# First attention in float32 as a pipeline by batch, adapters in float32, second attention's end on two bank pairs

**Profile.** How to read it: one execution, slowest core, us unless ns; L and a number is a source line. 1 busy time by engine, 2 the same in 40 slices (tenths; PEclk the granted TensorE clock), 3 DMA queues, 4 the chain that set the end, 5 groups by cost and what they waited for, 6 DMA issues and landing times.

```text
span 580.1 us, 7054 instructions
## 1 busy us (share of the span) xinstructions
PE 427.4 (74%) x2676; PEld 338.2 (58%) x2676; DVE 374.7 (65%) x698; ACT 210.8 (36%) x321; POOL 166.4 (29%) x178
## 2 busy tenths in 40 slices
PE   3647767965899987998999999977489982001276
PEld 2446756433555545866989989866368872000165
DVE  4376776447478894524544545467846668999965
ACT  3212211222577654324454444424245534111021
POOL 1040100039656520022122221102422205855300
PEclk9678986555599998977999999997779995555557
DMA  7500001001212110010111111010000000000002
GB/s 259 169 0 2 0 1 73 1 0 36 75 39 75 57 57 0 19 37 22 51 47 46 55 36 37 1 49 35 28 27 28 1 0 0 0 1 1 0 2 72
DMA packets 11992, 20.88 MB, mean 36 GB/s; under 512 B 1866, under 2 KB 6198, under 8 KB 11830
## 3 DMA queue, kind: packets, MB, share of 16 engines
q1 hardware_dynamic: 11958, 20.43, 10.7%
HBM read 19.31 MB, written 1.05 MB: 35 GB/s over the span
## 4 chain that ended last, share of the span: by engine, by line
PE 58%; DVE 25%; ACT 4%; POOL 4%; issue 4%; DMA 2%; SPq 1%; DVEq 0%; ACTq 0%; POOLq 0%
PE banks L1018 11%; PE banks L1019 11%; PE banks L1020 11%; PE banks L986 3%; PE banks L122 3%; PE banks L124 2%; PE banks L123 2%; DVE xn_all L182 2%; PE banks L702 2%; DVE stats L171 2%; PE banks L217 2%; DVE xt_lo L231 2%; DVE arena_f L835 2%; PE banks L704 2%; POOL rstd L195 2%
## 5 line engine op out<-in xcount | busy, mean ns | idle before, releaser
L1018 PE MATMUL banks<-arena_r 128*128 128x256 f32 x248 | 70.5, 284 | 1.4 <-DVE arena_f L1193 1.4
L1019 PE MATMUL banks<-arena_r 128*128 128x256 f32 x248 | 70.3, 283 | 0.0
L1020 PE MATMUL banks<-arena_r 128*128 128x256 f32 x248 | 70.2, 283 | 0.0
L1018 PE MATMUL banks<-xt_hi,arena_r 128*128 128x512 f32 x148 | 63.6, 430 | 8.2 <-DVE xt_lo L231 6.0
L1100 POOL TENSOR_TENSOR arena_r<-arena_f,arena_r 128x512 fp32r<-128x512 f32 x25 | 33.4, 1336 | 120.5 <-ACT arena_r L1116 120.5
L1182 DVE TENSOR_TENSOR arena_r<-arena_f,arena_r 128x1024 fp32r<-128x1024 f32 x25 | 35.1, 1404 | 50.5 <-ACT arena_r L1140 50.5
L1019 PE MATMUL banks<-xt_lo,arena_r 128*128 128x512 f32 x148 | 62.6, 423 | 0.0
L1020 PE MATMUL banks<-xt_hi,arena_r 128*128 128x512 f32 x148 | 61.7, 417 | 0.0
L193 POOL TENSOR_SCALAR veps<-mv 128x4 f32<-128x4 f32 (+2 forms) x17 | 3.9, 231 | 177.7 <-DVE mv L174 177.6
L835 DVE TENSOR_REDUCE arena_f<-banks 128x4 f32<-128x1024 f32 x32 | 38.6, 1216 | 17.4 <-PE banks L945 17.2
L1220 DVE TENSOR_TENSOR arena_f<-arena_f 128x1024 f32<-128x1024 f32 x22 | 27.0, 1225 | 35.4 <-ACT arena_f L1132 35.2
(11 more groups left out here) (242 smaller groups left out, 1008.0 us busy)
## 6 DMA issues: line engine op xcount, KB each, us to landing
arena_f<-in_l1f_w SPq DMA_DIRECT2D x25, 256.0 KB, 2.6
arena_f<-in_l1a_k SPq DMA_DIRECT2D x8, 512.0 KB, 3.6
arena_f<-in_l2f_w SPq DMA_DIRECT2D x6, 384.0 KB, 3.0
CT<-in_ctx_t SPq DMA_DIRECT2D x1, 1024.0 KB, 4.9
X<-in_x SPq DMA_DIRECT2D x2, 512.0 KB, 8.5
CN<-in_ctx SPq DMA_DIRECT2D x1, 1024.0 KB, 13.0
out_x<-X SPq DMA_DIRECT2D x2, 512.0 KB, 2.9
arena_f<-in_l0a_w SPq DMA_DIRECT2D x1, 768.0 KB, 8.3
```

What stands on the lines that cost most here:

```text
L1018: pe.matmul(out, ll, rh, start=start, stop=False, skip_group_check=True)
L1019: pe.matmul(out, lh, rl, start=False, stop=False, skip_group_check=True)
L1020: return pe.matmul(out, lh, rh, start=False, stop=stop, skip_group_check=True)
```

**Starting point.**

- time of the profiled execution: 582.21 us
- its span: 580.1 us
- PE busy: 427.4 us (74%), 2676 instructions
- PE weight loads: 338.2 us (58%)
- DVE busy: 374.7 us (65%)
- ACT busy: 210.8 us (36%)
- POOL busy: 166.4 us (29%)
- PE clock, granted, mean: 0.809 of full

**Reference program.**

```python
# first attention: query = layernorm(x), kv = context
q = query @ Wq.T
gate = sigmoid(query @ Wg.T + bg)
k, v = split(kv @ Wkv.T, 2)
q, k = feature(q), feature(k)            # x > 0: x + 1, else exp(x), per head
kv_summary = einsum('bhsd,bhse->bhde', k, v)
z = 1.0 / (einsum('bhld,bhd->bhl', q, k.sum(axis=-2))[..., None] + 1e-6)
attn = einsum('bhld,bhde->bhle', q, kv_summary) * z
out = attn * gate @ Wo.T                 # x = x + tanh(g) * out
# adapters: top 2 of 8 experts of rank 16 by x @ Wr, each x @ Wd, then @ Wu
```

**Patch.** The first attention keeps its operands in float32, with one matmul call where there were three, and no parts. Its work goes batch by batch: keys run four batches ahead, summaries three, and the output of a batch comes one turn after its attention. The feature map becomes min(exp(x), 1) + max(x, 0), with the exponential and the positive part on ScalarE. The gate is projected transposed, with its bias in the activation, and the attention is transposed before it is gated. The context is loaded in two halves. Both adapters project in float32 from one copy of the transposed rows. At the end of the second attention the last scores alternate between two bank pairs, and a piece of the next norm's scaling comes earlier on VectorE.

```diff
@@ -240,276 +240,280 @@
 def l0_attention(m, stage):
...
+    AHEAD, SUMMED = 4, 3
+    kv_bank = lambda b: m.bank[b % 2]
+    sum_bank = m.bank[2][:, :].rearrange("p (c n) -> p c n", c=KC)
+    num_bank = m.bank[3][:, :].rearrange("p (c n) -> p c n", c=KC)
+    xt_banks = m.banks2[2]
+    row_bank = lambda c: m.bank[4 + c]
+    attn_bank = m.bank[6][:, 0:D].rearrange("p (c n) -> p c n", c=KC)
+    out_bank = m.bank[7][:, 0:D]
...
     def scalar(act):
+        def keys(b):
+            act.wait_ge(kv_proj, b + 1)
+            after(act, k_ready, b - 1)
+            act.activation(k_exp[b % 2][:, :], kv_bank(b)[:, 0:D], ACT.Exp).then_inc(k_parts, 1)
+            act.activation(k_relu[b % 2][:, :], kv_bank(b)[:, 0:D], ACT.Relu).then_inc(k_parts, 1)
+            after(act, kv_sum, b - 1)
+            act.activation(v_one[b % 2][:, :, 0:P], kv_bank(b)[:, D:2 * D].rearrange("p (c n) -> p c n", c=KC), ACT.Copy).then_inc(v_ready, 1)
+
+        def rows(g):
+            act.wait_ge(xt_raw, g + 1)
+            act.activation(xt[g][:, :, :, :], xt_banks[:, :].rearrange("p (c j n) -> p c j n", c=KC, j=G), ACT.Copy).then_inc(xt_ready, 1)
+
+        def queries(g, c):
+            act.wait_ge(q_proj, KC * g + c + 1)
+            after(act, q_ready, KC * (g - 1) + c + 1)
+            act.activation(q_exp[:, c, :], row_bank(c)[:, :], ACT.Exp).then_inc(q_parts, 1)
+            act.activation(q_relu[:, c, :], row_bank(c)[:, :], ACT.Relu).then_inc(q_parts, 1)
+
+        def gates(g, c):
+            act.wait_ge(g_proj, KC * g + c + 1)
+            act.activation(g_tanh[g][:, c, :], row_bank(c)[:, :], ACT.Tanh, bias=half_bg[:, c:c + 1], scale=0.5).then_inc(g_ready, 1)
+
         act.wait_ge(m.const_in, 32)
         act.activation(m.tg[:, :], m.gates_raw[:, :], ACT.Tanh).then_inc(m.tg_ready, 1)
         keys(0)
+        keys(1)
+        keys(2)
+        rows(0)
+        keys(3)
+        queries(0, 0)
+        queries(0, 1)
+        act.wait_ge(bg_ready, 1)
+        gates(0, 0)
+        gates(0, 1)
+        for b in range(NB):
+            if b == 0:
+                rows(1)
+            elif b == 1:
+                queries(1, 0)
+                queries(1, 1)
+            elif b < G:
+                gates(1, b - 2)
+            if b + AHEAD < NB:
+                keys(b + AHEAD)
 
...
+        def key_features(b):
+            dve.wait_ge(k_parts, 2 * b + 2)
+            after(dve, kv_sum, b - 1)
+            dve.scalar_tensor_tensor(k_feat[b % 2][:, :], k_exp[b % 2][:, :], 1.0, k_relu[b % 2][:, :], ALU.min, ALU.add).then_inc(k_ready, 1)
+
+        def query_features(g, c):
+            dve.wait_ge(q_parts, 2 * (KC * g + c) + 2)
+            dve.scalar_tensor_tensor(q_feat[g][:, c, :], q_exp[:, c, :], 1.0, q_relu[:, c, :], ALU.min, ALU.add).then_inc(q_ready, 1)
+
+        def masked(b):
+            dve.wait_ge(kv_sum, b + 1)
+            after(dve, num_ready, b - AHEAD + 1)
+            into = summary[b % AHEAD]
+            dve.tensor_tensor(into[:, :, 0:P], sum_bank[:, :, 0:P], m.blockdiag.unsqueeze(1).broadcast_to((P, KC, P)), ALU.mult)
+            dve.tensor_tensor(into[:, :, P:P + 8], sum_bank[:, :, P:P + 1].broadcast_to((P, KC, 8)),
+                              m.headcol.unsqueeze(1).broadcast_to((P, KC, 8)), ALU.mult).then_inc(summary_ready, 1)
+
+        def attention(b):
+            n = b % 2
+            dve.wait_ge(num_ready, b + 1)
+            m.step(dve.tensor_scalar(z_den[n][:, :, :], num_bank[:, :, P:P + 8], 1e-6, None, ALU.add))
+            m.wait_steps(dve)
+            m.step(dve.reciprocal(z[n][:, :, :], z_den[n][:, :, :]))
+            m.wait_steps(dve)
+            after(dve, attn_raw, b - 1)
+            dve.tensor_tensor(attn[n][:, :].rearrange("p (c h d) -> p c h d", c=KC, h=8), num_bank[:, :, 0:P].rearrange("p c (h d) -> p c h d", h=8),
+                              z[n][:, :, :].unsqueeze(3).broadcast_to((P, KC, 8, HD)), ALU.mult).then_inc(attn_ready, 1)
+
+        def gate(b):
+            g, j = divmod(b, G)
+            dve.wait_ge(attn_raw, b + 1)
+            dve.wait_ge(g_ready, KC * g + KC)
+            after(dve, out_ready, b - 1)
+            dve.scalar_tensor_tensor(gated[b % 2][:, :, :], g_tanh[g][:, :, j * P:(j + 1) * P], 1.0, attn_bank[:, :, :], ALU.add, ALU.mult).then_inc(gated_ready, 1)
+
+        def output(b):
+            dve.wait_ge(out_ready, b + 1)
+            dve.scalar_tensor_tensor(m.X[:, b, :], out_bank[:, :], half_tg[:, 0:1], m.X[:, b, :], ALU.mult, ALU.add).then_inc(m.x_done, 1)
+
+        norm.moments(dve, 0)
+        key_features(0)
+        norm.scale(dve, 0, lambda j: xn[0][:, j, :])
+        dve.wait_ge(bg_in, 16)
+        dve.tensor_scalar(half_bg[:, :], bg[:, :], 0.5, None, ALU.mult).then_inc(bg_ready, 1)
         dve.wait_ge(m.tg_ready, 1)
         m.step(dve.tensor_scalar(half_tg[:, :], m.tg[:, 0:1], 0.5, None, ALU.mult))
+        key_features(1)
+        masked(0)
+        key_features(2)
+        masked(1)
+        norm.moments(dve, 1)
+        key_features(3)
+        norm.scale(dve, 1, lambda j: xn[1][:, j, :])
+        query_features(0, 0)
+        query_features(0, 1)
+        masked(2)
+        for b in range(NB):
+            attention(b)
+            if b == 2:
+                query_features(1, 0)
+                query_features(1, 1)
+            if b:
+                output(b - 1)
+            gate(b)
+            if b + AHEAD < NB:
+                key_features(b + AHEAD)
+            if b + SUMMED < NB:
+                masked(b + SUMMED)
+            if b == G + 1:
+                next_moments(dve, 0)
+            elif b == G + 2:
+                next_head(dve)
+        output(NB - 1)
+
+    def tensor(pe):
+        def keys(b):
+            pe.wait_ge(m.ctx_in[b // G], 16)
+            after(pe, v_ready, b - 1)
+            for c in range(KC):
+                mm = pe.matmul(kv_bank(b)[:, :], m.CT[:, c, b, :], W[:, c, KV:Q], start=c == 0, stop=c == KC - 1)
+            mm.then_inc(kv_proj, 1)
+
+        def sums(b):
+            pe.wait_ge(k_ready, b + 1)
+            pe.wait_ge(v_ready, b + 1)
+            after(pe, summary_ready, b)
+            for c in range(KC):
+                mm = pe.matmul(sum_bank[:, c, 0:P + 1], k_feat[b % 2][:, c * P:(c + 1) * P], v_one[b % 2][:, c, :], start=True, stop=True)
+            mm.then_inc(kv_sum, 1)
+
+        def turn(g):
+            pe.wait_ge(norm.xn, norm.xn_at(G * g + G))
+            after(pe, g_ready, KC * g)
+            for c in range(KC):
+                for j in range(G):
+                    mm = pe.transpose(xt_banks[:, (c * G + j) * P:(c * G + j + 1) * P], xn[g][:, j, c * P:(c + 1) * P], m.ident)
+            mm.then_inc(xt_raw, 1)
+
+        def rows(first, g, o, ready):
+            for c in range(KC):
+                mm = pe.matmul(row_bank(o)[:, :], W[:, c, first + o * P:first + (o + 1) * P], xt[g][:, c, :, :], start=c == 0, stop=c == KC - 1)
+            mm.then_inc(ready, 1)
+
+        def queries(g, o):
+            pe.wait_ge(xt_ready, g + 1)
+            rows(Q, g, o, q_proj)
+
+        def gates(g, o):
+            pe.wait_ge(q_parts, 2 * (KC * g + o) + 2)
+            rows(GATE, g, o, g_proj)
+
+        def num(b):
+            g, j = divmod(b, G)
+            pe.wait_ge(q_ready, KC * g + KC)
+            pe.wait_ge(summary_ready, b + 1)
+            after(pe, attn_ready, b)
+            for c in range(KC):
+                mm = pe.matmul(num_bank[:, c, 0:P + 8], q_feat[g][:, c, j * P:(j + 1) * P], summary[b % AHEAD][:, c, :], start=True, stop=True)
+            mm.then_inc(num_ready, 1)
+
+        def attention_turn(b):
+            pe.wait_ge(attn_ready, b + 1)
+            after(pe, gated_ready, b)
+            for c in range(KC):
+                mm = pe.transpose(attn_bank[:, c, :], attn[b % 2][:, c * P:(c + 1) * P], m.ident)
+            mm.then_inc(attn_raw, 1)
+
+        def output(b):
+            pe.wait_ge(gated_ready, b + 1)
+            after(pe, m.x_done, m.x_at(stage, b))
+            for c in range(KC):
+                mm = pe.matmul(out_bank[:, :], gated[b % 2][:, c, :], W[:, c, O:O + D], start=c == 0, stop=c == KC - 1)
+            mm.then_inc(out_ready, 1)
+
+        pe.wait_ge(w_in[0], 16)
+        pe.wait_ge(ones_ready, 2)
         keys(0)
+        keys(1)
+        sums(0)
+        keys(2)
+        sums(1)
         pe.wait_ge(m.const_in, 32)
+        turn(0)
+        keys(3)
+        pe.wait_ge(w_in[1], 16)
+        queries(0, 0)
+        queries(0, 1)
+        sums(2)
+        gates(0, 0)
+        gates(0, 1)
+        for b in range(NB):
+            num(b)
+            if b == 0:
+                turn(1)
+            elif b == 1:
+                queries(1, 0)
+                queries(1, 1)
+            elif b < G:
+                gates(1, b - 2)
+            if b:
+                output(b - 1)
+            attention_turn(b)
+            if b + AHEAD < NB:
+                keys(b + AHEAD)
+            if b + SUMMED < NB:
+                sums(b + SUMMED)
```

(205 more changed lines are left out.)

33 lines of the change are left out of this document (8 added, 25 removed).

**Outcome.** New time over old: 0.9136, so faster.

The changed kernel takes 530.68 us (median of 4 runs, 529.58 to 531.87), a ratio of 0.9136 to the kernel before (95% interval 0.908 to 0.9193). The profiled execution took 531.87 us, with a span of 529.8 us. Each ratio compares runs with runs of the kernel before in the same series, and leaves out on both sides runs in a second, slower state, over 1.5% above the fastest.

A forecast was written before the change was run, and what follows sets the result against it. The first attention was taken as bound by hand-overs, not one engine. Savings of 16 us there, 9 in the adapters and 2 at the second attention's end made 27, less 4 for the clock: 556 us, 8 in 10 between 546 and 570.

The forecast's parts named there:

- the lead-in of the first attention: First attention before its loop over batches: keys, queries and gates, partly at half clock, from about 5.5 to about 30 us.
- 4 us off for the clock: Whole kernel: 4 us given back for PE's clock from the summed saving of 27 us.
- bound by hand-overs: First attention before the change: no single engine bounds it; PE busy 7.50 of 10 us at a clock of 0.67.
- The earlier start: First attention: PE starts at about 5.5 us instead of 17.6, since no split precedes the first product.
- the sum of the turns: First attention's loop over batches: first five turns some 6 us each, last three 2.5, next norm between; end near 70 us.
- The second attention's end: Three scores go under an exponential, saving 1.5 us, and the norm put earlier saves 0.5.
- The way to the slower side: New attention wholly at half clock: 48 us of PE work become 96, end near 100 us, kernel 583; slower given 0.06.

**Why the prediction was wrong.**

The direction was right and the size was not: 556 us were forecast, with a range from 546, and 530.68 us were measured. The gain has two main causes of about equal size. In the first attention PE hardly waits any more: from its first product on its idle time fell from 24.8 to 4.9 us, and the stage ended 25.3 us earlier. In the two adapters, rewritten in float32, PE's clock rose, also in products that nobody touched: the output part of the first one fell from 22.8 to 13.4 us. The step that failed is the clock: the forecast put half clock into the lead-in of the first attention, left the adapters' clock as it was, and took 4 us off for the clock where it gave time back.

- **The first attention was to save 16 us and saved 25.3.** It was called bound by hand-overs, and that was right. It ended at 86.35 us before and at about 61.1 after. PE's busy time from its first product on fell little (52.25 to 49.00 us; 48 were counted), so some 20 of the 25.3 us are idle time. The float32 products by themselves gave nothing: in the old order, with one of them for three and the copies kept, the kernel's ratio to the one before was 1.0056 (1.0 to 1.0112). The gain needs the order by batch, the missing copies and subtractions, or both; 9.7 us of PE's idle time before stood behind low parts, and the two were not run apart.
- **The earlier start is worth 2.2 us, and not the 12 that the forecast read.** It put the first product at 5.5 us instead of 17.6. In the trace before, 17.6 us is the third batch's keys after a wait; the first product stood at 9.4 us, and in the changed kernel it stood at 7.2 us, behind the load of its weights. This misreading cost the forecast little, because the stage's end was added up from the turns.
- **The step that failed in the first attention is the clock of its lead-in, and in a smaller part the sum of the turns.** The products ahead of the loop over batches, counted as partly at half clock, were to last from 5.5 to 30 us; they ran from 7.2 to 25.1 us, 17.9 us in place of 24.5. A record of 512 columns took 0.43 us there, its length at full clock; only the first eight took 5.17 us, where eight later ones take 3.43. The loop and its end then took 36 us, against 40 in the forecast. The forecast carried the half clock of the split products, which run at half from 17.6 to 30.5 us in the kernel before, over to products of another form and order. With the first product held back to 17.9 us the float32 stage was recorded at 1.00 too.
- **The adapters were to save 4 to 5 us each and saved 14.1 and 8.6.** The sum came out for what the change rewrites, in part by luck: the first adapter up to its output part fell from 15.9 to 11.2 us, the copies by about the 0.9 us a group that were counted and the products by 2.7 us against 2.6. But the first group's products grew from 3.4 to 4.0 us and the second's fell from 5.4 to 2.1, by the clock at which each ran. Its output part, which nobody touched, fell from 22.8 to 13.4 us, because it ran at a clock of 0.98 in place of 0.50. In the last adapter the second group's projections and the outputs ran at full clock as well (2.13 us for 16 records, where the first group's took 3.99). The forecast put this effect at nothing. With the adapters of two parts put back the kernel took 554.59 us, and the first adapter 38.5 us, although the new attention stood ahead of it; with the float32 adapters alone in the old kernel it took 556.73 us, and the first adapter 26.8 us. So the adapters' own rewriting brings the clock, worth some 24 us with their own saving.
- **The second attention's end was to save 2 us and saved nothing.** The stage took 96.4 us before and 97.5 after. The scores do go under the exponentials, but the next norm's scaling was put ahead of the last batch's reciprocal, and DVE waits there for POOL. This is read from the chain of waits; with the old banks and the old order put back the kernel took 535.38 us, not to be told from the changed one.
- **The way to the slower side did not come.** It supposed half clock through the whole attention; beyond its first eight records the trace shows none there.

What stays open is what in the adapters' projections decides the clock. With the old copies and waits but one float32 product for three the kernel took 542.27 us, about halfway between the two forms; the first adapter took 31.1 us, between 38.5 with three split products and 22.3 to 26.8 with the float32 copy. So the form of the products counts, and the copies with the waits they bring count too; which of these two acts on the clock was not run apart. The 3.8 us gained in the stages between, which are hardly changed, cannot be credited to the change: with PE's first product held back and the same code behind it these stages took 327.3 us, against 324.6 in the changed kernel and 328.4 before.

**What to carry to other kernels.**

Where no engine is busy all the time, count the idle time of the busiest one from its first instruction to the end of the stage; that is what a change of order and fewer hand-overs can take away, here some 20 of 24.8 us, while a quarter more work per product hardly showed. Take the first instruction from a list of what the engine did, since a chain of waits shows only the steps that ended last. When a change makes a stage denser, ask also what PE's clock will be in the unchanged products behind it, as a gain with a price of its own; here that was 9.4 us in one place. A step that is moved ahead in an engine's program brings its own waits with it, and what stands behind it pays them, as the last reciprocal did here.

**What the runs showed of the hardware.**

- The output part of the first adapter ran 22.70 us at a granted clock of 0.50 in the kernel before, with PE busy for 21.84 us of it; the same 48 records ran at 0.98 in the changed kernel. The time that an engine shows as busy did not by itself bring the clock back.
- A float32 product of 512 columns takes two records of 0.43 us at full clock (1.72 us for four records in the keys), and one float32r product of 512 columns 0.23 us in the kernel before, so float32 costs nearly four times one product and about a quarter more than three. The Trainium skill (FP8 and Floating Point Precision, section TensorE Precision Notes) says that true FP32 takes four passes through the array; by these numbers the trace agrees (0.86 / 0.23 = 3.7).
- The first four keys products took 5.17 us (8 records) from 7.2 us on, and 6.07 us from 17.9 us on, where 8 records later take 3.43 us, while the recorded clock of those stretches is 1.00. In the kernel before, float32r records of 512 columns began every 0.43 us from 9.95 to 13.36 us, as they do later at a granted clock near half (0.53 from 18 to 24 us), and then every 0.24 to 0.27 us, all with 1.00 on record. The first few microseconds of PE are slower than the recorded clock tells.
